# Both grouped convolutions of a small transformer as dense 16-channel products, with shifted row copies through DRAM

**Profiler page.** How to read it: one execution, slowest core, us unless ns; L and a number is a source line. 1 busy time by engine, 2 the same in 40 slices (tenths; PEclk the granted TensorE clock), 3 DMA queues, 4 the chain that set the end, 5 groups by cost and what they waited for, 6 DMA issues and landing times. The chain is left out here.

```text
span 2374.1 us, 43139 instructions
## 1 busy us (share of the span) xinstructions
PE 1915.4 (81%) x14694; PEld 1329.8 (56%) x14694; DVE 1428.9 (60%) x4140; ACT 1180.8 (50%) x2785; POOL 1135.4 (48%) x2002
## 2 busy tenths in 40 slices
PE   7978999978776888786899888889488887678891
PEld 6866888866332343343455447778234443267781
DVE  6997999955663555475788844323478886333232
ACT  3435666653443677553566544334156764443340
POOL 2534555543354555345567672522666545124225
PEclk9998999999796999898899969899568977589995
DMA  8000000000000000000000005556000000045572
GB/s 259 1 1 1 1 1 1 2 1 0 1 1 1 1 2 1 1 1 1 2 2 2 10 29 154 157 176 194 18 20 6 2 1 24 14 129 176 169 205 78
DMA packets 93945, 109.50 MB, mean 46 GB/s; under 512 B 12945, under 2 KB 76833, under 8 KB 93601
## 3 DMA queue, kind: packets, MB, share of 16 engines
q1 hardware_dynamic: 85536, 89.96, 12.7%
q0 software_dynamic: 8192, 16.79, 2.4%
HBM read 78.14 MB, written 28.57 MB: 45 GB/s over the span
## 5 line engine op out<-in xcount | busy, mean ns | idle before, releaser
L1998 ACT ACTIVATE a2prob<-PS 128x512 f32<-128x512 f32 x256 | 143.9, 598 | 109.5 <-PE PS L1767 82.8
L1535 DVE TENSOR_REDUCE a2mx<-PS 128x4 f32<-128x1024 f32 x128 | 156.0, 1219 | 61.0 <-PE PS L1743 43.1
L2449 POOL DMA_INDIRECT gy<-rows_out,pos x96 | 90.7, 944 | 165.2 <-DMA rows_out<-m1byo 62.7
L1535 DVE TENSOR_REDUCE a1mx<-PS 128x6 f32<-128x768 f32 x128 | 121.8, 952 | 51.4 <-PE PS L1750 50.8
L2001 ACT ACTIVATE a0prob<-PS 128x1024 f32<-128x1024 f32 x128 | 127.3, 1028 | 50.8 <-PE PS L1767 50.5
L1998 ACT ACTIVATE a1prob<-PS 128x384 f32<-128x384 f32 x256 | 116.4, 490 | 72.5 <-PE PS L1767 71.0
L241 DVE SCALAR_TENSOR_TENSOR cv_y<-cv_gl,k_conv_w,cv_y 128x256 f32<-128x256 f32 x320 | 131.3, 477 | 19.6 <-ACT cv_y L349 10.2
L280 PE MATMUL PS<-cv_rT,cv_diag 128*128 128x256 f32 x640 | 142.2, 382 | 0.0
L1360 POOL TENSOR_SCALAR_AFFINE_SELECT a1prob<-a1prob 128x256 f32<-128x256 f32 x256 | 97.8, 411 | 78.7 <-ACT a1prob L1998 78.0
L280 PEld LDWEIGHTS PS<-cv_rT,cv_diag 128*128 128x128 f32 x640 | 121.3, 191 | 16.9
L2480 DVE TENSOR_SCALAR m1ahid<-PS,m1awr 128x256 f32<-128x256 f32 x92 | 40.3, 479 | 148.3 <-PE PS L2577 95.4
(11 more groups left out here) (528 smaller groups left out, 5402.5 us busy)
## 6 DMA issues: line engine op xcount, KB each, us to landing
m1awr<-in_wtab SPq DMA_DIRECT2D x46, 514.0 KB
m1bwr<-in_wtab SPq DMA_DIRECT2D x46, 514.0 KB
rows_in<-cv_blank SPq DMA_DIRECT2D x46, 128.0 KB, 2.1
m1axin<-rows_in SPq DMA_DIRECT2D x46, 128.0 KB
rows_out<-m1ayo SPq DMA_DIRECT2D x46, 128.0 KB
m1bxin<-rows_in SPq DMA_DIRECT2D x46, 128.0 KB
rows_out<-m1byo SPq DMA_DIRECT2D x46, 128.0 KB
X<-in_x SPq DMA_DIRECT2D x4, 512.0 KB, 6.2
```

Source lines behind the costliest of these rows:

```text
L1535: v.tensor_reduce(mx[:, 2 * j:2 * j + 2, :], MB[:, :, 0:SEG * seg_len].rearrange("p h (s n) -> p h s n", n=seg_len), AX.X, ALU.max).then_i ...
L1998: act.activation(prob[:, h % RING, 0:n_prob], SB[(b * NH + h) % NSB][:, 0:n_prob], ACT.Exp, scale=scale).then_inc(s["exp"], 1)
L2449: pool.indirect_dma_start(gy[:, (u * HALF + t) % GY, k, :], None, ys[u], bass.IndirectOffsetOnAxis(ap=pos[:, u, k, t:t + 1], axis=0))\
```

**Starting point.**

| | us |
|---|---|
| median of the three runs | 2293.94 |
| lowest, highest | 2292.66, 2307.22 |
| profiled execution, first to last instruction | 2374.1 |
| convolution stage in it, to its last instruction | 188.2 |

**Task.**

```python
h = layernorm(x).transpose(0, 2, 1)      # 16 x 128 channels x 256 tokens
h = gelu(conv1(h))       # grouped: channel c gives 4 outputs, 5 taps, bias
h = conv2(h)             # grouped: those 4 x 5 taps give channel c again, bias
h = layernorm(h.transpose(0, 2, 1) + layernorm(x), ln0_g, ln0_b)
# then four layers of linear attention on h, a feed-forward block,
# two mixtures of experts, three attentions, two more mixtures
```

**Patch.** The stage keeps its eight steps of two sequences, but the tokens are now split into even and odd (`(m p)`: token 2m+p). The 128 channels are cut into 8 groups of 16.

- First norm: as before, on `xp`, a copy of the activations in the new layout; per step instead of per sequence. Statistics run four steps ahead. VectorE, not ScalarE, copies the transposed rows to `rT`.
- `rT` of a step (128 channels x 520 elements) is written by SyncE to a DRAM buffer (`shelf`). SyncE waits for it to land, then issues six reads: read `k` brings the rows shifted by `k` tokens to 16 partitions of `im`, for all 8 groups side by side (128 pieces of 1032 bytes). `im` has three slots. A 97th partition holds ones, for the bias.
- `conv1`: for each group one matmul, 97 rows deep, 128 outputs (2 parities x 4 x 16 channels), 256 columns (2 sequences x 128 tokens of a parity).
- `hidden`: one GELU per four groups, 128 x 1024.
- The second convolution moves to TensorE (`conv2`): for each group one matmul from `im` with `wr` (residual and bias) and three from `gl` with `w2`, each with 32 outputs (2 parities x 16 channels) into a quarter of the PSUM partitions.
- VectorE copies the sums (`take_y`), and does `normed2` as subtract and multiply; GpSimd only makes `rstd` for it.
- The weight matrices are spread from small tables by two VectorE operations (`expand`), `wr` is loaded whole (97 rows x 256).
- SyncE's first stage issues 12 constants of `linear_phase` after step 1's reads. `X` itself, the other constants and the 46 zero fills move to a new SyncE program in `linear_phase`.

The core of the diff (the norms, whose operations stay, are left out):

```diff
+    M2 = N // 2
+    WIN = M2 + 2
+    SPAN = U * WIN
+    GC = 16
+    NG = C // GC
+    SH = TAPS + 1
+    KR = SH * GC + 1
+    QG = P // RW
+    SETS = NG // QG
+    RING = 3
...
+        bank_c = [PS[:, 2 * k:2 * k + 2, :].rearrange("p b (j n) -> p (b j) n", n=U * M2) for k in range(SETS)]
+        bank_r, bank_y, bank_t, bank_b = (PS[:, 4 + k, :] for k in range(4))
+        turned = bank_t.rearrange("m (u p s q c) -> m u s q p c", u=U, p=NT, s=SETS, q=QG, c=GC)
+        hv = HT[:, :, :].rearrange("c (i u) (m p) -> c i u p m", u=U, p=NT)
...
+        def windows(i, gi):
+            return im[0:KR, i % RING, gi, :].rearrange("p (u x) -> p u x", u=U)[:, :, 0:M2]
...
         def _(sp):
+            xd = g["x_dram"].rearrange("b (m p) c -> m b p c", p=NT)
+            sp.dma_start(xp[:, 0:2 * U], xd[:, 0:2 * U]).then_inc(s["x_first"], 16)
...
+            for dst, src in weights:
+                sp.dma_start(dst, src).then_inc(s["w"], 16)
...
+                sp.dma_start(xp[:, 4 * q:4 * q + 4], xd[:, 4 * q:4 * q + 4]).then_inc(s["x_rest"], 16)
+            for i in range(steps):
+                sp.wait_ge(s["rT"], i + 1)
+                if i >= 2:
+                    sp.wait_ge(s[f"im{(i - 2) % RING}"], 16 * SH * ((i - 2) // RING + 1))
+                sp.dma_start(shelf[i % 2], rT[:, i % 2].rearrange("c t x -> c (t x)")).then_inc(s["kept"], 16)
+                sp.wait_ge(s["kept"], 16 * (i + 1))
+                if i >= RING:
+                    sp.wait_ge(s["cy"], SETS * (i - RING + 1))
+                for k in range(SH):
+                    at, par = divmod(k, NT)
+                    sp.dma_start(im[GC * k:GC * (k + 1), i % RING, :, 0:SPAN - 2],
+                                 kept[i % 2][:, :, par, at:at + SPAN - 2]).then_inc(s[f"im{i % RING}"], 16)
+                if i == 1:
+                    for dst, src in g["loads"]:
+                        sp.dma_start(dst, src).then_inc(s["later"], 16)
             sp.wait_ge(s["later"], 16 * len(g["loads"]))
...
+            pool.wait_ge(s["shift1"], 1)
+            for q in range(RING):
+                pool.wait_ge(s["zero"], 8 + q)
+                pool.memset(im[KR - 1:KR, q, :, :], 1.0).then_inc(s["zero"], 1)
+            pool.wait_ge(s["zero"], 8 + RING)
...
+                if there(i + 4):
+                    root1(i + 4)
                 if there(i - 1):
                     root2(i - 1)
...
+                v.wait_ge(s["w"], first)
+                n = NG * NT * MULT
+                v.tensor_tensor(w1[0:KR - 1, :, :].rearrange("p g (k c) -> p (g k) c", c=GC), spread(v1[0:KR - 1, :], GC),
+                                m1[0:KR - 1, :].unsqueeze(1).broadcast_to([KR - 1, n, GC]), ALU.mult).then_inc(s["w1"], 1)
+                n = NG * 3 * NT
+                v.tensor_tensor(w2[:, :, :, :].rearrange("p g d (k c) -> p (g d k) c", c=GC), spread(v2[:, :], GC),
+                                m2[:, :].unsqueeze(1).broadcast_to([P, n, GC]), ALU.mult).then_inc(s["w2"], 1)
...
+                if i == 2:
+                    v.wait_ge(s["x_rest"], 48)
...
+            def take_r(i):
+                v.wait_ge(s["zero"], 8)
+                v.wait_ge(s["rt"], i + 1)
+                if i >= 2:
+                    v.wait_ge(s["kept"], 16 * (i - 1))
+                v.tensor_copy(rT[:, i % 2].rearrange("p t (u x) -> p t u x", u=U)[:, :, :, 1:1 + M2],
+                              bank_r.rearrange("p (t u m) -> p t u m", t=NT, u=U)).then_inc(s["rT"], 1)
+
+            def take_y(i):
+                v.wait_ge(s["cy"], SETS * (i + 1))
+                finished(v, s["yt"], i - 1)
+                v.tensor_copy(ys[:, :, :, :].rearrange("p s u m -> p (s u m)"), bank_y).then_inc(s["ys"], 1)
...
+                        k = u * NT + t
+                        last = v.tensor_scalar(r2[:, u, t, :], bank_t[:, k * C:(k + 1) * C], mv[:, 1, k, 0:1],
+                                               rstd[:, 1, k:k + 1], ALU.subtract, ALU.mult)
+                last.then_inc(s["out2"], 1)
...
+                if there(i - 1):
+                    take_y(i - 1)
+                if there(i + 4):
+                    stats1(i + 4)
+                if there(i - 1):
+                    stats2(i - 1)
+                if i == -2:
+                    expand()
+                if there(i + 2):
+                    take_r(i + 2)
+                if there(i - 1):
+                    normed2(i - 1)
...
+            pe.wait_ge(s["w"], first)
...
+            def conv1(i, k):
+                if k == 0:
+                    pe.wait_ge(s["zero"], 8 + RING)
+                    pe.wait_ge(s["w1"], 1)
+                    pe.wait_ge(s[f"im{i % RING}"], 16 * SH * (i // RING + 1))
+                finished(pe, s["gl"], SETS * (i - 1) + k)
+                for q in range(QG):
+                    last = pe.matmul(bank_c[k][:, q, :], lhsT=w1[0:KR, QG * k + q, :], rhs=windows(i, QG * k + q),
+                                     start=True, stop=True)
+                last.then_inc(s["c1"], 1)
+
+            def conv2(i, k):
+                if k == 0:
+                    pe.wait_ge(s["w2"], 1)
+                    finished(pe, s["ys"], i - 1)
+                pe.wait_ge(s["gl"], SETS * i + k + 1)
+                n = U * M2
+                for q in range(QG):
+                    pe.matmul(bank_y[RW * q:RW * (q + 1), k * n:(k + 1) * n], lhsT=wr[0:KR, QG * k + q, :],
+                              rhs=windows(i, QG * k + q), start=True, stop=False, skip_group_check=True)
+                for d in range(3):
+                    for q in range(QG):
+                        last = pe.matmul(bank_y[RW * q:RW * (q + 1), k * n:(k + 1) * n], lhsT=w2[:, QG * k + q, d, :],
+                                         rhs=gl[:, i % 2, QG * k + q, :, d:d + M2], start=False, stop=(d == 2),
+                                         skip_group_check=True)
+                last.then_inc(s["cy"], 1)
...
             for i in range(-2, steps + 1):
-                if there(i + 1):
-                    conv1(i + 1, 0)
+                if there(i):
+                    conv1(i, 0)
                 if there(i - 1):
                     turn_y(i - 1)
+                if there(i):
+                    conv1(i, 1)
                 if there(i + 2):
                     turn_r(i + 2)
-                if there(i + 1):
-                    conv1(i + 1, 1)
+                if there(i):
+                    conv2(i, 0)
+                    conv2(i, 1)
                 if there(i - 1):
                     turn_back(i - 1)
...
+                act.wait_ge(s["c1"], SETS * i + k + 1)
+                finished(act, s["cy"], SETS * (i - 2) + k)
+                act.activation(gl[:, i % 2, QG * k:QG * (k + 1), :, 1:1 + M2],
+                               bank_c[k].rearrange("p q (u m) -> p q u m", u=U), ACT.Gelu).then_inc(s["gl"], 1)
...
+                act.wait_ge(s["unt"], i + 1)
+                act.activation(hv[:, i], bank_b.rearrange("c (u p m) -> c u p m", u=U, p=NT), ACT.Identity,
+                               bias=g["ln0_b"][:, 0:1], scale=g["ln0_g"][:, 0:1]).then_inc(s["h"], 1)
...
+                if there(i):
+                    hidden(i, 0)
                 if there(i + 3):
                     normed1(i + 3)
-                if there(i - 1):
-                    normed2(i - 1)
-                if there(i + 1):
-                    hidden(i + 1, 1)
+                if there(i):
+                    hidden(i, 1)
                 if there(i - 1):
                     save(i - 1)
...
+        @block.sync
+        def _(sp):
+            xd = g["x_dram"].rearrange("b (h p) c -> p b h c", p=P)
+            sp.dma_start(g["X"][:, :, :, :], xd).then_inc(s["late"], 16)
+            for dst, src in g["late_loads"]:
+                sp.dma_start(dst, src).then_inc(s["late"], 16)
+            sp.wait_ge(s["blank"], 1)
+            for u in range(PARTS):
+                rows = g["xs"][u].rearrange("(k p f) c -> k p (f c)", p=P, f=SLOTS // P)
+                for k in range(TILES):
+                    sp.dma_start(rows[k], blank[:, :]).then_inc(s["rows"], 16)
+            sp.wait_ge(s["late"], 16 * (len(g["late_loads"]) + 1))
+            sp.wait_ge(s["rows"], 16 * PARTS * TILES)
...
         for n, shape in LATER.items():
-            const(n, list(shape))
+            const(n, list(shape), "loads" if n in LINEAR else "late_loads")
```

More of the change, by code:

```diff
@@ L97, in conv_phase @@
     steps = B // U
-    taps = MULT * TAPS
+    M2 = N // 2
[8 more added lines that the diff above has]
+    RING = 3
     with ExitStack() as ctx:
-        s = semaphores(nc, ctx, "cv", "x_first x_rest w later blank rows diag zero c1 gl y0 tap0 tap1 rt rT yt unt h "
-                                      "stats1 mv1 ve1 nm1 rstd1 shift1 out1 stats2 mv2 ve2 nm2 rstd2 shift2 out2")
+        s = semaphores(nc, ctx, "cv", "x_first x_rest w later zero w1 w2 stats1 mv1 ve1 nm1 rstd1 shift1 out1 rt rT kept im0 im1 im2 "
```

(53 more changed lines are left out.)

297 lines of the change are left out of this document (111 added, 186 removed).

**Estimate beforehand.** TensorE, busy 147.9 us of the 188.2 us convolution stage with VectorE beside it, was taken as the bound; 26 + 83.3 + 2 + 7.3 = 118.6 us, 69.6 less, gave 2224, range 2208 to 2260.

**Outcome.** The kernel now needs 3.3% less time.

The changed kernel takes 2221.76 us (median of 4 runs, 2220.45 to 2230.04) where the kernel before, run beside it, takes 2298.69: a ratio of 0.967 [0.964, 0.969], 76.9 us less. The forecast was 2224.

The account below looks back on a forecast made before the run.

Parts of the forecast that it names:

- The start, 26: Convolution stage before its first product: input, write to DRAM and six reads would end at 26 us, bounds 23 and 34.
- Rival 1: Row copies become the bound: six narrow reads take 8.3 us, a step 11.1, the time 2237; chance 0.42.
- The wait at step 2, 2: TensorE's wait for step 2's row copies behind the next stage's loads: 0 to 6 us, taken as 2.
- TensorE's 83.3 us: TensorE's work from the first product on: eight steps of products, transposes and slow start, some 10.6 us a full step.
- The change of the array's width: Price on TensorE of changing its tile width around conv2: 0.34 us each, two a step, 0.7 us.
- slow start: TensorE's first burst after idling runs slower, 10.52 us against 8.80 before the change: 1.7 us added.
- The tail, 7.3: Stage end after the last conv2, from copy through norm and transposes to `save`: 7.3 us in place of 26.
- the moved work, 0: Loads and fills moved into the linear stage would lengthen it by 0 to 2 us, taken as 0.
- Rival 2: conv2's small matmuls don't run abreast: 0.22 us an instruction, 82 us more in all, time 2306; chance 0.04.
- Rival 3: The DRAM trip is serial: six reads of 4.29 us don't overlap, a step is 28.4 us, time 2368; chance 0.04.
- GpSimd's fills: Three fills of the ones row before the second `root1`: 2.7 us each, 8 us, over by about 16 us, not late.
- `wr`'s one engine: Loading 97 rows on one DMA engine would take 4.2 us, moving the start to 30 and the time to 2228.

Follow-up runs that it names:

- e2: Changed kernel with each of the six reads filling every sixth partition instead of 16 neighbours, weight tables permuted to match: 2218.43 us, ratio 0.965.
- e5: Changed kernel with each of a step's six reads issued a second time into unused memory, products waiting for all twelve: 2297.18 us, one run.
- e4: Changed kernel with conv2's loops over quarter and shift exchanged, so one quarter's products follow one another: 2254.68 us, ratio 0.979.
- e3: Changed kernel with the 97 rows of `wr` loaded as 96 rows and one row: 2225.71 us, one run.

**Why the prediction was right, and where it was not.**

The forecast's account held in the main: `conv2` runs abreast, the tail shrinks to one norm, and TensorE's work bounds the late full steps with the row copies just hidden. Two things it had called covered were late by a little: `turn_back` waits 0.7 us for the norm twice, and step 6 waits 0.3 us for the copies. The predicted stage end was 118.6; the last `save` ends at 114.15. That small difference is four larger ones.

*The start, 26, came at 29.8.* The write landed at 21.6 (20.9 forecast), since the last of the input was there at 15.7 and not at 14. The rest is the six reads: 8.1 us where 5.1 were put in. Rival 1's price for them, 8.3, was the right one, and e2 shows its cause. The rule in "SBUF — State Buffer" of the Trainium skill, section "Door 1: The DMA port swizzle", gives 104 GB/s for partitions 0 to 15. The trace agrees that a narrow target is slow, and its number is somewhat higher: 118 to 129 GB/s while only the reads move, 98 with issue and landing. A rate of this kind should have set the term.

*The wait at step 2, 2, cost 6.6.* From `turn_back` to `conv2` are 11.5 us there (48.77 to 60.26) and 4.9 in the full step (81.66 to 86.58). The forecast had the write land at 40, by 2 us plus some; it landed near 45, behind the loads' bytes, and its reads took 8. Nearly half of the price (6.6 less the wait of 3.56) is the low clock after the gap, which the forecast had not put in.

*TensorE's 83.3 us were 70.5* (29.76 to 106.9, less the 6.6). The largest error is in the transposes: I counted four as eight instructions and 0.88 us, though the earlier trace rows show four records, 0.44 to the next burst. That a float32 matmul is two instructions holds for the products and not for the transposes. Twenty times 0.44 is 8.8 us. The change of the array's width, 0.34 us each, costs 0.1 at most: `conv2` begins 0.53 after the start of four transposes, where `conv1` begins after 0.44, and `turn_back` follows it without a gap. That is 5.6 us less. What made the longer burst of the earlier trace rows longer stays open. `conv2` at 3.60 instead of 3.8 gives 1.6 more. Against that stand 0.9 us of slow start and 1.4 of small waits of `turn_back` for `normed2`, which I had called covered (0.7 in two steps). This leaves 0.9 us that I can't assign but for the 0.3 of step 6.

*The tail, 7.3, is 7.25* (106.9 to 114.15), and the moved work, 0, is 1.9, inside its bounds of 0 to 2.

So 118.6 + 3.8 + 4.6 - 12.8 - 0.05 = 114.15. The time was right to 2 us because the two DMA terms, taken too low, and the transposes, taken too high, stood against each other. That was luck: with the transposes counted rightly the forecast would have had the stage end at 109.8, 4.3 us too early. The low end of the range has a slip too: the bounds it names, with the wait at step 2 at nothing, add up to 105.6 and not 104.

*The rivals.* Rival 1 was right on the time of six reads and wrong on the step: it chained the next write behind the reads, 11.1 us, but the trace has the write of the next rows issued 5.3 us after the first read (82.19 to 87.46), while they still move, and the chain is 8.3 to 8.9 us. That is about TensorE's own step, and e5 shows that it decides at double the bytes. Rival 2 falls by the 0.056 us an instruction, and e4 shows that it is a matter of order. Rival 3 falls by landings of 4.4 us that overlap: six reads in 8.

*Two judgements on the start were wrong, and neither shows in the total.* GpSimd's fills I called not late (8 us, over by 16): they took 5.59 and were over at 13.75, but the second `root1` stood behind them, and e3 found them to be the next wait. And `wr`'s one engine I left out of the sum. "DMA: Bandwidth & Descriptors" of the Trainium skill, on why a DMA increments its semaphore by 16, says that a transfer uses the largest number up to 16 of engines that divides its slowest dimension, which for 97 rows is one. The trace agrees with the rule: `wr` landed 6.4 us after its issue (5.05 to 11.49), and split, the input behind it came 2.9 us earlier. Its price at the start was hidden as long as the two other waits stood beside it.

**What to carry to other kernels.**

Where two engines bound a stage together, relieving one may give little (here 8 or 10 us of 74), so price a rewrite by the work left on all of them, and then by the norm or wait that their work had covered. A load into few neighbouring partitions is slow by its destination: spread its rows over the partitions, and give bulk loads with a later need no place ahead of a chain in the same queue. Count instructions in the trace's own records. Taking work off one engine shows the chain that it had covered, so time that chain first. And expect several equal waits at a start: taking one away shows the next.

**What the runs showed of the hardware.**

- Four small matmuls ran abreast (0.056 us an instruction) when neighbours in the program went to different quarters of PSUM, two (0.112) when eight in a row went to one quarter.
- Reads into 16 neighbouring partitions each moved 118 to 129 GB/s, though the six together filled 96 partitions. Strided partitions made a read land sooner (4.4 to 2.8 us) and its issue longer (0.43 to 0.60 us). With six reads in a row the issue becomes a part of the wait.
- Work taken off TensorE came back in part as a lower clock: with nearly a third less to do in each step the same eight instructions took 2.89 us behind a gap of 2.3 us, and a step was 8.78 us where at full clock it was 7.11.
- A fill of 2080 elements on one partition took GpSimd 1.83 us (5.59 for three), where 2.7 were taken from VectorE's rate.
